# Routed attention on eight cores: rank sums, one-hots and weight loads of the first group in another order

## Chip, cores and metric

The kernel runs on all 8 cores of one Trainium2 chip. Each core computes one of the eight samples of the batch, and no core talks to another. The time of a run is the device time of the slowest core in microseconds (us), lower is better.

## What is computed

The whole function is x + attention stack, then x + routed block. The change lies in the routed block (and in the semaphores of its weight loads), so only that part of the reference stands here, cut down. `n` is 512 tokens, `d` 256, `g` 4 groups, `NQ` 256 queries, `NK` 128 keys, `H` 8 heads of `DH` 64.

```python
q_logits = jnp.einsum('bnd,gd->bgn', x, w_qr)
q_top, q_idx = jax.lax.top_k(q_logits, NQ)
q_scores = jax.nn.sigmoid(q_top)[..., None]
queries = x[bidx, q_idx]
kv_logits = jnp.einsum('bnd,gd->bgn', x, w_kvr)
kv_top, kv_idx = jax.lax.top_k(kv_logits, NK)
kv_scores = jax.nn.sigmoid(kv_top)[:, :, None, :, None]
key_values = x[bidx, kv_idx]
q = jnp.einsum('bgnd,ged->bgne', queries, w_q)
kv = jnp.einsum('bgnd,ged->bgne', key_values, w_kv)
...
attn = jax.nn.softmax(jnp.einsum('bghid,bghjd->bghij', q, k) * DH ** (-0.5), axis=-1)
o = jnp.einsum('bghij,bghjd->bghid', attn, v)
o = jnp.einsum('bgne,gde->bgnd', o, w_out) * q_scores
summed = jnp.zeros_like(x).at[b2, flat_idx].add(flat_o)
counts = jnp.zeros((b, n), x.dtype).at[b2, flat_idx].add(1.0)[..., None]
return jnp.where(counts > 0, summed / jnp.clip(counts, 1e-05), null_token)
```

So each group picks its 256 query tokens and its 128 key tokens by the size of a logit, runs attention with a null key in front, and adds its rows back to the tokens they came from.

## The kernel before

The program has two parts. `phase_dense` (about 0 to 190 us on the slowest core) computes everything up to the logits. `phase_routed` does the routed block, with one hand-written instruction list for each of TensorE (PE), VectorE (DVE), ScalarE (ACT), GpSimd (POOL) and the DMA queue SyncE (SP). Each engine runs its list in order; engines wait for each other on counting semaphores.

Top-k is done by ranking. There are 8 logit rows m = 0 to 7: queries of group 0, keys of group 0, queries of group 1, and so on. For each row four steps are needed:

- `logit_row(m)` (PE, 4 transposes, L1542) spreads the row over all partitions in PSUM.
- `compare(m)` (DVE, 4 instructions of 512, 384, 256 and 128 columns, L1857) writes a 0/1 matrix `not_after` and row sums. There are two such matrices (`AHEAD = 2`), so `compare(m)` waits for the sums of row m-2.
- `earlier_sums(m)` (PE, 1 + 10 small matmuls, L1553 and L1557) adds the matrices up.
- `rank(m)` (DVE, 1 instruction, L1865) gives `place`, the rank of each token.

Two ranked rows give a group its one-hot matrices. `one_hot(dve, n)` makes those of groups 0, 1 and 2 on DVE, `one_hot(pool, 3)` makes group 3's on POOL (8 instructions, L1364 and L1366) and waits for all eight ranks. Group 0 gathers its rows by a matmul with the one-hots. Groups 1 to 3 turn them into token numbers: `indices(n)` is 12 small matmuls on PE (L1600), then a reduction (L1886) and a cast (L1888) on DVE. `gather_rows(n)` on POOL then issues three indirect DMAs (L1399), each for 128 rows of the DRAM table `by_token`. That table is written by one DMA (L1413), once `x2` (the rotated tokens) is done.

The loop `for n in range(G)` runs over groups; in its body the rows of group n+1 are prepared while group n does its attention. The PE's body, in order: `scores(n, 0)`, `scores(n, 1)` (L1664), for group 0 `value_proj(0)` (L1575), for n > 0 `output(n - 1)` (L1723) and for n = 1 `indices(3)`; then `scores(n, 2)`, for n > 0 `scatter(n - 1)` (L1736), `turn_rows(n + 1)` (L1613, transposes of the gathered rows), `scores(n, 3)`, `query_proj(n + 1)` (L1575), `to_keys` (L1674), `key_proj`, `to_keys`, `value_proj(n + 1)`, `place_row(n)` (L1681), `weigh(n)` (L1710). Into the first pass the rank work of rows 4 to 7 and `indices(2)` are slotted by hand.

Waits that matter here: `turn_rows(1, 0)` waits for the three gathers. `scores(1, 0)` writes PSUM bank 0, which still holds the row that `one_hot_back(0)` (DVE, 2 instructions, L1872) reads, so it waits for that. `indices(3)` waits for POOL's one-hots. `scatter(0)` waits for all ranks and for DVE's cast of `indices(3)`.

SP loads `null_v` (1 MB) and then the weights of groups 1 to 3 (`raw`, 1.5 MB each) one behind the other as soon as the phase starts; each load has a semaphore of its own.

Of the kernel before, what the change touches and what calls it, by code (L numbers as in the profile page):

```python
# [73 lines left out]
def phase_dense(nc, t, dr):  # L74


    with ExitStack() as ctx:
# [171 lines left out]
        def _(sp):  # L249
# [23 lines left out]
            for c in range(3):  # L273
                sp.dma_start(t["raw_first"][:, c * ND * E:(c + 1) * ND * E], dr["ws"][0][:, c * ND * E:(c + 1) * ND * E])\
                    .then_inc(t[f"raw0{c}"], 16)
            sp.dma_start(t["wall"][:, :, :], dr["wc"].rearrange("g p n -> p g n")).then_inc(t["wall_loaded"], 16)
# [972 lines left out]
def phase_routed(nc, t, dr):  # L1249

    with ExitStack() as ctx:  # L1251
# [80 lines left out]
        def ws(g, name):  # L1332
# [3 lines left out]
        s = {n: ctx.enter_context(nc.semaphore("c_" + n)) for n in (  # L1336
            "raw1", "raw2", "raw3", "x2_ps", "x2_hi", "x2_lo",
            "gates_act", "gates_dve", "row_ps", "compared", "link", "sums_ps", "place",
# [4 lines left out]
            "hot_t", "sum_ps", "fin")}  # L1343
        for name in ("stored", "raw00", "raw01", "raw02", "wall_loaded"):
            s[name] = t[name]
# [25 lines left out]
        @block.sync  # L1371
        def _(sp):
            sp.dma_start(null_v[:, :, :], dr["nv"].to_broadcast([P, G * E]).rearrange("p (g e) -> p g e", g=G))\
                .then_inc(s["null_v_loaded"], 16)
            for g in range(1, G):
                sp.dma_start(w_raw[g][:, :], dr["ws"][g]).then_inc(s[f"raw{g}"], 16)
            for k in range(NT):

                sp.wait_ge(s["fin"], k + 1)
                sp.dma_start(dr["out"][0, k * P:(k + 1) * P, :], x1[:, k, :]).then_inc(s["stored"], 16)  # L1380
            sp.wait_ge(s["stored"], NT * 16)
# [148 lines left out]
        def _(pe):  # L1530
# [15 lines left out]
            def earlier_sums(m):  # L1546

                pe.wait_ge(s["compared"], NT * (m + 1))
                need(pe, "place", m - 1 if m < EARLY_RANKS else m)
                if m in (4, 7):  # L1550

                    pe.wait_ge(s["index_ready"], (m - 1) // 3)
                pe.matmul(bank(RANK_BANKS[m])[:, 0:NT], from_end[:, :], tile_ends[:, :], start=True, stop=False,  # L1553
# [40 lines left out]
            def indices(n):  # L1594

                pe.wait_ge(s["hot"], 8 * (n + 1))
                pe.wait_ge(s["place"], (4, 7, 8)[n - 1])
                for c in range(3):
                    for k in range(NT):
                        last = pe.matmul(bank(7)[:, 8 + 2 * c:10 + 2 * c], hot_b[:, k, c * P:(c + 1) * P],  # L1600
                                         t["tok"][:, 2 * k:2 * k + 2], start=(k == 0), stop=(k == NT - 1))
                last.then_inc(s["index_ps"], 1)
# [14 lines left out]
            def query_proj(n):  # L1617
                pe.wait_ge(s["xg_ready"], n * 2 + 2)
                pe.wait_ge(s[f"raw{n}" if n else "raw00"], 16)
                for c in range(2):  # L1620
# [6 lines left out]
            def key_proj(n):  # L1627
                pe.wait_ge(s["qT_ready"], n * 2 + 1)
                pe.wait_ge(s[f"raw{n}" if n else "raw01"], 16)
                for e in range(NE):  # L1630
# [13 lines left out]
            def value_proj(n):  # L1644
                pe.wait_ge(s["kT_ready"], 2 * n + 2)
                pe.wait_ge(s[f"raw{n}" if n else "raw02"], 16)
                parts(bank(4), [(xg[:, d, NQ:W2], ws(n, "wv")[:, d, :]) for d in range(ND)]).then_inc(s["v_ps"], 1)
# [130 lines left out]
            for n in range(G):  # L1778
# [30 lines left out]
                scores(n, 2)  # L1809
                if n == 0:  # L1810
                    earlier_sums(5)
                    logit_row(6)
                else:
                    scatter(n - 1)
                for d in range(ND):
                    turn_rows(n + 1, d)
                scores(n, 3)
                query_proj(n + 1)
                if n == 0:
                    earlier_sums(6)  # L1820
                    logit_row(7)
                to_keys(n, 0, 0)
# [5 lines left out]
                if n == 0:  # L1828
                    earlier_sums(7)
                if n:  # L1830
# [4 lines left out]
                place_row(n)  # L1835
                weigh(n)
            output(G - 1)
            scatter(G - 1)

        @block.vector  # L1840
        def _(dve):
# [152 lines left out]
            for n in range(G):  # L1994
# [24 lines left out]
                if more:  # L2019
                    reciprocals(n, 0)  # L2020
                if n == 0:
                    rank(5)
                    compare(6)
                if more:
                    maxima(n, 3)
                    if n == 0:
                        rank(6)
                        one_hot(dve, 2)
                    reciprocals(n, 1)
                else:  # L2030
# [5 lines left out]
                if n == 0:  # L2036
                    indices(2)
                    compare(7)
                    rank(7)
                turned(n, 1)  # L2040
                if more:
                    values(n + 1)
                    one_hot_back(n)
                low_heads(n)
                if not more:
                    one_hot_back(n)
# [5 lines left out]
def build(nc, x, co_d, cr_d, cw_d, wa_d, wm_d, wb_d, bo_d, ws_d, wc_d, null_d, nv_d, out):  # L2052
    dr = dict(x=x, co=co_d, cr=cr_d, cw=cw_d, wa=wa_d, wm=wm_d, wb=wb_d, bo=bo_d, ws=ws_d, wc=wc_d, null=null_d, nv=nv_d, out=out)
    with ExitStack() as ctx:
# [10 lines left out]
        for name, shape in (("wall", [P, G, WC_N]), ("raw_first", [P, WS_N]), ("gate_t", [P, NT, G, 32]), ("null_out", [P, D]),  # L2065
                            ("rest", [P, H * L - G * WC_N - WS_N - NT * P - D])):
            t[name] = ctx.enter_context(nc.sbuf_tensor(name, shape, F32))
        for name in ("stored", "routing_loaded", "wall_loaded", "raw00", "raw01", "raw02"):
            t[name] = ctx.enter_context(nc.semaphore(name))
# [97 lines left out]
```

## Time and profile before

| | us |
|---|---|
| time, three runs | 303.67 median (302.97 to 337.08) |
| profiled execution | 304.51, its slowest core's span 302.6 |
| spans of the eight cores | 294.3 to 302.6 |
| PE busy, core 0 | 281.1 of 302.6 (93%) |
| DVE busy | 182.0 (60%) |
| ACT busy | 143.2 (47%) |
| POOL busy | 96.4 (32%) |

All rows below are of this one profiled execution, and of core 0, its slowest, unless another core is named. A timeline row gives its start, how long it is busy, the engine, the line, the operation, its output and inputs, and how many instructions are merged in it; the bracket behind it is the idle time of the engine before it and what ended that.

### The profile page before, as it was taken

To read this page: it belongs to the slowest core of one execution; us is meant where nothing else is said; L and a number is where in the kernel's file an instruction comes from. 1 tells how busy PE (TensorE), PEld (TensorE's weight loads), DVE (VectorE), ACT (ScalarE), POOL (GpSimd) and SP (SyncE) were. 2 spreads that over 40 slices of the span, in tenths; PEclk is the share of its full clock that TensorE was granted. 3 is DMA by queue.
4 is the path that set the end of the run, shared out by engine and by line. 5 is a ranking of instruction groups with operands and counts; after the bars stand their busy time and mean duration, and the time that the engine had idled before them with its cause. 6 is when DMAs were issued, how large, how long until landed. Compare 5 with 4: busy or idle time off the path is not lost. (4 is left out here: it accounts for less than half of the span.)

```text
span 302.6 us, 4928 instructions; the slowest of 8 cores (294.3 to 302.6 us)
## 1 busy us (share of the span) xinstructions
PE 281.1 (93%) x1812; PEld 212.3 (70%) x1812; DVE 182.0 (60%) x459; ACT 143.2 (47%) x381; POOL 96.4 (32%) x72
## 2 busy tenths in 40 slices
PE   8599959999899999999899999999896999999994
PEld 6346736545454868888797887768676688887784
DVE  4647976777746556544469711587737643746573
ACT  2367665786785142222475722112460264572741
POOL 5426639500000033000026500750517945522200
PEclk9689996999999999999999999799998999999998
DMA  7981230000000093000000000498201000100002
GB/s 154 327 236 50 100 141 0 2 2 1 3 0 0 1 344 145 2 0 0 3 0 0 2 2 0 155 334 347 57 0 44 15 2 18 38 0 0 2 0 72
DMA packets 5431, 19.66 MB, mean 65 GB/s; under 512 B 624, under 2 KB 2416, under 8 KB 4512
## 3 DMA queue, kind: packets, MB, share of 16 engines
q1 hardware_dynamic: 4400, 14.44, 14.4%
q0 software_dynamic: 1008, 4.90, 4.7%
q8 instruction: 15, 0.25, 0.3%
q14 instruction: 8, 0.07, 0.1%
HBM read 18.25 MB, written 1.06 MB: 64 GB/s over the span
## 5 line engine op out<-in xcount | busy, mean ns | idle before, releaser
L966 DVE TENSOR_REDUCE mtok<-ps 128x1 f32<-128x512 f32 x64 | 40.8, 686 | 12.9 <-PE ps L575 12.3
L387 ACT ACTIVATE p_t<-ps 128x512 f32<-128x512 f32 x64 | 34.3, 602 | 15.5 <-PE ps L601 15.4
L601 PE MATMUL ps<-stack_q,stack_k 128*128 128x512 f32 x64 | 26.1, 451 | 3.2 <-DMA stack_q<-mrow 3.0
L575 PE MATMUL ps<-stack_k,stack_q 128*128 128x512 f32 x64 | 25.6, 434 | 0.6 <-DVE mtok L966 0.3
L1462 ACT ACTIVATE p<-ps,fneg 128x129 f32<-128x129 f32 x64 | 22.6, 377 | 6.4 <-DVE fneg L1914 6.4
L1419 POOL TENSOR_TENSOR p<-p,frec 128x1024 f32<-128x1024 f32 x7 | 13.3, 1897 | 36.4 <-DVE frec L1922 36.4
L601 PEld LDWEIGHTS ps<-stack_q,stack_k 128*128 128x128 f32 x64 | 12.5, 202 | 15.3 <-ACT p_t L387 9.9
L1857 DVE SCALAR_TENSOR_TENSOR not_after<-ps,logits,mask_b 128x512 bf16<-128x512 f32 (+3 forms) x32 | 15.5, 546 | 4.9 <-PE ps L1542 4.9
L615 PE MATMUL ps<-p_t,va 128*32 128x512 f32 x128 | 17.0, 604 | 0.4 <-ACT p_t L387 0.3
L1575 PE MATMUL ps<-xg,raw 128*128 128x256 f32 (+1 forms) x96 | 17.1, 331 | 0.0
L575 PEld LDWEIGHTS ps<-stack_k,stack_q 128*128 128x128 f32 x64 | 12.8, 202 | 4.9 <-ACT stack_k L363 1.7
L1575 PEld LDWEIGHTS ps<-xg,raw 128*128 128x128 f32 x96 | 14.5, 191 | 1.6 <-ACT xg L1444 0.5
L1914 DVE TENSOR_REDUCE fneg<-ps 128x4 f32<-128x516 f32 x16 | 10.7, 687 | 6.7 <-PE ps L1664 6.7
L403 ACT ACTIVATE tg<-ps 128x512 f32<-128x512 f32 x8 | 4.8, 598 | 20.5 <-PE ps L672 20.5
L327 POOL TENSOR_TENSOR k_e<-k_pos,k_e 128x768 f32<-128x768 f32 x1 | 1.8, 1837 | 38.9 <-ACT k_e L490 38.9
L1462 ACT ACTIVATION_READ_ACCUMULATOR p<-ps,fneg 128x1 f32 x64 | 13.7, 215 | 0.0
L1054 DVE SCALAR_TENSOR_TENSOR gT<-tg,ps 128x512 f32<-128x512 f32 x8 | 5.5, 688 | 12.9 <-ACT tg L403 12.9
L1524 ACT ACTIVATE oT_hi<-ps 128x512 fp32r<-128x512 f32 x8 | 4.8, 598 | 17.6 <-PE ps L1710 17.6
L1399 POOL DMA_INDIRECT first_rows<-by_token,token_at x9 | 8.8, 978 | 10.5 <-DMA by_token<-p 8.3
L1944 DVE COPY pT<-ps 128x512 f32<-128x512 f32 x14 | 9.2, 684 | 4.6 <-PE ps L1674 4.5
L295 POOL TENSOR_TENSOR small<-small 128x4 f32<-128x4 f32 x2 | 2.1, 1029 | 29.8 <-DVE small L1126 29.8
L361 ACT ACTIVATE stack_q<-ps 64x512 fp32r<-64x512 f32 x16 | 9.4, 590 | 3.4 <-PE ps L552 3.1
(298 smaller groups left out, 753.3 us busy)
## 6 DMA issues: line engine op xcount, KB each, us to landing
raw<-in_ws SPq DMA_DIRECT2D x3, 1536.0 KB, 16.1
mlp_raw<-in_wm POOLq DMA_DIRECT2D x3, 1024.0 KB, 5.4
wall<-in_wc SPq DMA_DIRECT2D x1, 2064.0 KB, 12.5
raw_first<-in_ws SPq DMA_DIRECT2D x3, 512.0 KB, 5.8
wa<-in_wa SPq DMA_DIRECT2D x2, 512.0 KB, 7.9
null_v<-in_nv SPq DMA_DIRECT2D x1, 1024.0 KB, 7.2
wb_raw<-in_wb SPq DMA_DIRECT2D x1, 896.0 KB, 11.9
by_token<-p POOLq DMA_DIRECT2D x1, 528.0 KB, 8.8
```

The costliest lines, as they stand in the source:

```text
L361: act.activation(stack_q[rows, 2 * pair + e, :], bank(SEL_BANKS[pair][0])[rows, :], ACT.Copy)\
L387: act.activation(p_t[:, step % 2, j, :], bank(later_bank(u)), ACT.Exp, scale=0.25)\
L575: pe.matmul(bank(u % 3), stack_q[:, h, c * P:(c + 1) * P], stack_k[:, h // 2, :], start=True, stop=True).then_inc(s["s_ps"], 1)
L601: pe.matmul(bank(later_bank(u)), stack_k[:, h // 2, kt * P:(kt + 1) * P], stack_q[:, h, :], start=True, stop=True).then_inc(s["st_ps"], 1)
L615: last = pe.matmul(bank(6)[STRIP * j:STRIP * (j + 1), :], va[:, kt, 4 * g + j, :], p_t[:, step % 2, j, :], start=(kt == 0), stop=(kt == NT ...
L966: dve.tensor_reduce(mtok[:, c, column:column + 1], bank(u % 3), AX, ALU.max).then_inc(s["smax"], 1)
L1419: pool.tensor_tensor(p[:, c, :, 0:NK], p[:, c, :, 0:NK], frec[:, FH * c:FH * c + FH, None].to_broadcast([P, FH, NK]), ALU.mult).then_inc(s ...
L1462: act.activation(p[:, u // 2, h, :], bank(2 * (u % 2) + a % 2)[:, (a // 2) * S1:(a // 2 + 1) * S1], ACT.Exp, bias=fneg[:, c:c + 1], accum_ ...
L1575: last = pe.matmul(out, a, b, start=(k == 0), stop=(k == len(pairs) - 1))
L1857: dve.scalar_tensor_tensor(not_after[:, m % AHEAD, j, j * P:], bank(ROW_BANKS[m])[:, j * P:], logits[:, j, r:r + 1], mask_b[:, 0:L - j * P ...
L1914: dve.tensor_reduce(fneg[:, 4 * u:4 * u + 4].rearrange("p (c a) -> p a c", a=2), bank(2 * (u % 2), 2).rearrange("p (a n) -> p a n", a=2)[: ...
L1944: dve.tensor_copy(pT[:, 4 * b:4 * b + 4, c * P:(c + 1) * P], bank(2 * c + b).rearrange("p (a n) -> p a n", a=4)).then_inc(s["pT_ready"], 1)
```

## The change

The weights of all groups now count on one semaphore `raw`. SP issues group 1's load at once, group 2's when the table `by_token` has been written and group 1's load has landed, and group 3's when group 2's has landed.

In the first pass of the loop, PE does the sums of row 5 and the logit row 6 behind `turn_rows(1)` and `scores(0, 3)`, the sums of row 6 and the logit row 7 behind `key_proj(1)`, and the sums of row 7 behind `weigh(0)`. DVE does `one_hot(dve, 2)` ahead of `compare(6)`, `rank(6)` behind `indices(2)`, `compare(7)` behind `values(1)` and `rank(7)` behind `low_heads(0)`. The sums of row 6 now wait for `indices(2)` of DVE, since both use PSUM bank 7. No computation is added or removed.

```diff
             for g in range(1, G):
-                sp.dma_start(w_raw[g][:, :], dr["ws"][g]).then_inc(s[f"raw{g}"], 16)
+                if g == 2:
+
+                    sp.wait_ge(s["by_token"], 16)
+                sp.wait_ge(s["raw"], 32 + 16 * g)
+                sp.dma_start(w_raw[g][:, :], dr["ws"][g]).then_inc(s["raw"], 16)
...
                 need(pe, "place", m - 1 if m < EARLY_RANKS else m)
-                if m in (4, 7):
-
-                    pe.wait_ge(s["index_ready"], (m - 1) // 3)
+                if m in (4, 6):
+
+                    pe.wait_ge(s["index_ready"], m // 2 - 1)
...
                 pe.wait_ge(s["hot"], 8 * (n + 1))
-                pe.wait_ge(s["place"], (4, 7, 8)[n - 1])
+                pe.wait_ge(s["place"], (4, 6, 8)[n - 1])
...
                 scores(n, 2)
-                if n == 0:
-                    earlier_sums(5)
-                    logit_row(6)
-                else:
+                if n:
                     scatter(n - 1)
                 for d in range(ND):
                     turn_rows(n + 1, d)
                 scores(n, 3)
+                if n == 0:
+                    earlier_sums(5)
+                    logit_row(6)
                 query_proj(n + 1)
-                if n == 0:
-                    earlier_sums(6)
-                    logit_row(7)
                 to_keys(n, 0, 0)
                 to_keys(n, 0, 1)
                 if n == 0:
@@ -1826,7 +1827,8 @@
                 key_proj(n + 1)
                 pe.wait_ge(s["qT_ready"], n * 2 + 4)
                 if n == 0:
-                    earlier_sums(7)
+                    earlier_sums(6)
+                    logit_row(7)
                 if n:
                     gates_to_rows(n)
                 for c in range(2):
@@ -1834,6 +1836,8 @@
                 value_proj(n + 1)
                 place_row(n)
                 weigh(n)
+                if n == 0:
+                    earlier_sums(7)
...
-                if n == 0:
-                    rank(5)
-                    compare(6)
                 if more:
                     maxima(n, 3)
                     if n == 0:
-                        rank(6)
+                        rank(5)
                         one_hot(dve, 2)
+                        compare(6)
                     reciprocals(n, 1)
                 else:
                     last_probabilities(0)
@@ -2035,13 +2037,17 @@
                     turned(n, 0)
                 if n == 0:
                     indices(2)
-                    compare(7)
-                    rank(7)
+                    rank(6)
                 turned(n, 1)
                 if more:
                     values(n + 1)
+                if n == 0:
+                    compare(7)
+                if more:
                     one_hot_back(n)
                 low_heads(n)
+                if n == 0:
+                    rank(7)
```

Left out of the diff: the renaming of the semaphores where they are declared and waited for (`query_proj`, `key_proj` and `value_proj` of group n wait for `raw` at 48 + 16 n).

The instruction lists of three places follow; the change adds lines to the file, so that the same line has a number higher by 4 in the changed kernel. First TensorE in the first pass, from `scores(0, 2)` on (`ps` is PSUM, `first_rows` holds the gathered rows, `raw_1` the weights of group 1, `xg` its turned rows). Before:

```order
L1664 MATMUL ps<-kT,qT 128x129 x4
L1553 MATMUL ps<-tile_ends,from_end 128x4
L1557 MATMUL ps<-ones_b,not_after 128x1 x10
L1542 MATMUL ps<-co,logits 128x128 x4
L1613 MATMUL ps<-co,first_rows 128x128 x6
L1664 MATMUL ps<-kT,qT 128x129 x4
L1575 MATMUL ps<-xg,raw_1 128x256 x8
```

Changed:

```order
L1668 MATMUL ps<-kT,qT 128x129 x4
L1617 MATMUL ps<-co,first_rows 128x128 x6
L1668 MATMUL ps<-kT,qT 128x129 x4
L1557 MATMUL ps<-tile_ends,from_end 128x4
L1561 MATMUL ps<-ones_b,not_after 128x1 x10
L1546 MATMUL ps<-co,logits 128x128 x4
L1579 MATMUL ps<-xg,raw_1 128x256 x8
```

The 1 + 10 small matmuls of the sums and the 4 transposes of the logit row moved from ahead of the six transposes of the gathered rows to behind them and `scores(0, 3)`.

Second, TensorE at the end of the first pass (`hot_b` are one-hots, `tok` token numbers, `pT` the turned probabilities). Before, from `indices(2)` on:

```order
L1600 MATMUL ps<-tok,hot_b 128x2 x12
L1575 MATMUL ps<-xg,raw_1 128x128 x8
L1553 MATMUL ps<-tile_ends,from_end 128x4
L1557 MATMUL ps<-ones_b,not_after 128x1 x10
L1674 MATMUL ps<-co,p 128x128 x8
L1575 MATMUL ps<-raw_1,xg 128x512 x2
L1681 MATMUL ps<-co,place 128x128 x4
L1710 MATMUL ps<-pT,v 64x256 x8
L1664 MATMUL ps<-kT,qT 128x129 x8
```

Changed, from `key_proj(1)`, the row behind `indices(2)`, on:

```order
L1579 MATMUL ps<-xg,raw_1 128x128 x8
L1557 MATMUL ps<-tile_ends,from_end 128x4
L1561 MATMUL ps<-ones_b,not_after 128x1 x10
L1546 MATMUL ps<-co,logits 128x128 x4
L1678 MATMUL ps<-co,p 128x128 x8
L1579 MATMUL ps<-raw_1,xg 128x512 x2
L1685 MATMUL ps<-co,place 128x128 x4
L1714 MATMUL ps<-pT,v 64x256 x8
L1557 MATMUL ps<-tile_ends,from_end 128x4
L1561 MATMUL ps<-ones_b,not_after 128x1 x10
L1668 MATMUL ps<-kT,qT 128x129 x8
```

The sums behind `key_proj(1)` were those of row 7; now those of row 6 stand there, with logit row 7, and those of row 7 stand behind `weigh(0)` (the row of `pT,v`), directly ahead of the scores of the next pass.

Third, VectorE at the same place, from `compare(7)` (before) and `values(1)` (changed) to the first maxima of the next pass (`v` are the values, `hot_t` the one-hots that put rows back, `oT_lo` the low parts of the heads). Before:

```order
L1857 SCALAR_TENSOR_TENSOR not_after,row_sum<-ps,logits,mask_b 128x512
L1857 SCALAR_TENSOR_TENSOR not_after,row_sum<-ps,logits,mask_b 128x384
L1857 SCALAR_TENSOR_TENSOR not_after,row_sum<-ps,logits,mask_b 128x256
L1857 SCALAR_TENSOR_TENSOR not_after,row_sum<-ps,logits,mask_b 128x128
L1865 TENSOR_TENSOR place<-ps,row_sum 128x4
L1944 COPY pT<-ps 128x4x128 x2
L1902 SCALAR_TENSOR_TENSOR v<-ps,first_rows,null_v 128x512
L1872 TENSOR_SCALAR hot_t<-ps,cr 128x512 x2
L1969 TENSOR_TENSOR oT_lo<-ps,oT_hi 128x512 x2
L1914 TENSOR_REDUCE fneg<-ps 128x2x2 x2
```

Changed:

```order
L1906 SCALAR_TENSOR_TENSOR v<-ps,first_rows,null_v 128x512
L1861 SCALAR_TENSOR_TENSOR not_after,row_sum<-ps,logits,mask_b 128x512
L1861 SCALAR_TENSOR_TENSOR not_after,row_sum<-ps,logits,mask_b 128x384
L1861 SCALAR_TENSOR_TENSOR not_after,row_sum<-ps,logits,mask_b 128x256
L1861 SCALAR_TENSOR_TENSOR not_after,row_sum<-ps,logits,mask_b 128x128
L1876 TENSOR_SCALAR hot_t<-ps,cr 128x512 x2
L1973 TENSOR_TENSOR oT_lo<-ps,oT_hi 128x512 x2
L1869 TENSOR_TENSOR place<-ps,row_sum 128x4
L1918 TENSOR_REDUCE fneg<-ps 128x2x2 x2
```

The four instructions of `compare(7)` moved from ahead of the copies of `pT` to between `values(1)` and `one_hot_back(0)` (`hot_t`), and `rank(7)` (the last row with `place`) from ahead of those copies to behind `low_heads(0)` (`oT_lo`).

## Rows read from the trace of the kernel before

**Rows 1.** Span and mean granted clock, the slowest and the fastest core

```profile
core 0: 302.6 us, clock 0.963
...
core 6: 294.3 us, clock 0.994
```

**Rows 2.** Waits of TensorE: engine, line, what it waited for, us, times, longest

```profile
PE ps L1613 <- DMA first_rows<-by_token,token_at: 1.6, 1, 1.6
PE ps L1600 <- DVE hot_b L1366: 0.8, 1, 0.8
```

**Rows 3.** Timeline of TensorE, 214 to 245 us

```profile
214.91 1.88 PE L1575 MATMUL ps<-raw_first,xg 128*128 128x512 f32 x4
...
217.37 0.17 PE L1553 MATMUL ps<-tile_ends,from_end 3*128 3x4 bf16 x1
...
219.99 0.85 PE L1613 MATMUL ps<-co,first_rows 128*128 128x128 f32 x6 [1.62 <-DMA first_rows<-by_token,token_at]
...
225.12 0.17 PE L1553 MATMUL ps<-tile_ends,from_end 3*128 3x4 bf16 x1
...
225.96 1.04 PE L1674 MATMUL ps<-co,p 128*128 128x128 f32 x8
...
228.14 2.03 PE L1575 MATMUL ps<-xg,raw 128*128 128x128 f32 x16
231.86 0.16 PE L1553 MATMUL ps<-tile_ends,from_end 3*128 3x4 bf16 x1 [1.68 <-DVE not_after L1857]
...
232.21 1.95 PE L1674 MATMUL ps<-co,p 128*128 128x128 f32 x8
233.96 2.71 PE L1575 MATMUL ps<-raw,xg 128*128 128x512 f32 x4
236.50 0.60 PE L1681 MATMUL ps<-co,place 128*128 128x128 f32 x4
...
238.91 1.16 PE L1664 MATMUL ps<-kT,qT 64*128 64x129 f32 x16
...
242.99 0.45 PE L1600 MATMUL ps<-tok,hot_b 128*128 128x2 bf16 x12
...
244.55 0.36 PE L1736 MATMUL ps<-oq_hi,hot_t 128*128 128x256 f32 x1 [0.47 <-issue]
```

**Rows 4.** Timeline of GpSimd, 204 to 244 us

```profile
204.08 0.86 POOL L1413 DMA_DIRECT2D by_token<-p  x1 [0.30 <-POOL p L1411]
213.20 1.06 POOL L1399 DMA_INDIRECT first_rows<-by_token,token_at  x1 [8.26 <-DMA by_token<-p]
...
215.83 0.95 POOL L1399 DMA_INDIRECT first_rows<-by_token,token_at  x1 [0.30 <-issue]
...
227.96 1.90 POOL L1419 TENSOR_TENSOR p<-p,frec 128x1024 f32<-128x1024 f32 x1 [7.52 <-DVE frec L1922]
...
233.78 0.94 POOL L1364 TENSOR_SCALAR hot_b<-cr,place 128x256 bf16<-128x256 f32 x1
...
239.72 1.03 POOL L1387 CAST wo_hi<-wall 128x1024 fp32r<-128x1024 f32 x1
240.83 2.41 POOL L1389 TENSOR_TENSOR wo_lo<-wall,wo_hi 128x1024 fp32r<-128x1024 f32 x1
```

**Rows 5.** DMA issues by line: KB each, median us from issue to landing

```profile
raw<-in_ws SPq DMA_DIRECT2D x3, 1536.0 KB, 16.1
```

**Rows 6.** Timeline of VectorE, 210 to 238 us

```profile
210.16 0.17 DVE L1888 CAST token_at<-token 128x3 uint32<-128x3 f32 x1
...
229.14 0.74 DVE L1888 CAST token_at<-token 128x3 uint32<-128x3 f32 x1
229.79 0.74 DVE L1857 SCALAR_TENSOR_TENSOR not_after<-ps,logits,mask_b 128x512 bf16<-128x512 f32 x1
...
237.37 1.40 DVE L1872 TENSOR_SCALAR hot_t<-ps,cr 128x512 fp32r<-128x512 f32 x2
```

**Rows 7.** TensorE in a stretch of 2 us: us, busy (instructions), granted clock, DMA share, GB/s

```profile
232.00:234.00 2.00, 2.00 (x20) 0.55 0.43 122
```

More of the change, by code:

```diff
@@ L274, in _ @@
                 sp.dma_start(t["raw_first"][:, c * ND * E:(c + 1) * ND * E], dr["ws"][0][:, c * ND * E:(c + 1) * ND * E])\
-                    .then_inc(t[f"raw0{c}"], 16)
+                    .then_inc(t["raw"], 16)
             sp.dma_start(t["wall"][:, :, :], dr["wc"].rearrange("g p n -> p g n")).then_inc(t["wall_loaded"], 16)
@@ L1336, in phase_routed @@
         s = {n: ctx.enter_context(nc.semaphore("c_" + n)) for n in (
-            "raw1", "raw2", "raw3", "x2_ps", "x2_hi", "x2_lo",
+            "x2_ps", "x2_hi", "x2_lo",
             "gates_act", "gates_dve", "row_ps", "compared", "link", "sums_ps", "place",
@@ L1343, in phase_routed @@
             "hot_t", "sum_ps", "fin")}
-        for name in ("stored", "raw00", "raw01", "raw02", "wall_loaded"):
+        for name in ("stored", "raw", "wall_loaded"):
             s[name] = t[name]
@@ L1618, in query_proj @@
                 pe.wait_ge(s["xg_ready"], n * 2 + 2)
-                pe.wait_ge(s[f"raw{n}" if n else "raw00"], 16)
+                pe.wait_ge(s["raw"], 48 + 16 * n)
                 for c in range(2):
@@ L1628, in key_proj @@
                 pe.wait_ge(s["qT_ready"], n * 2 + 1)
-                pe.wait_ge(s[f"raw{n}" if n else "raw01"], 16)
+                pe.wait_ge(s["raw"], 48 + 16 * n)
                 for e in range(NE):
@@ L1645, in value_proj @@
                 pe.wait_ge(s["kT_ready"], 2 * n + 2)
-                pe.wait_ge(s[f"raw{n}" if n else "raw02"], 16)
+                pe.wait_ge(s["raw"], 48 + 16 * n)
                 parts(bank(4), [(xg[:, d, NQ:W2], ws(n, "wv")[:, d, :]) for d in range(ND)]).then_inc(s["v_ps"], 1)
@@ L2067, in build @@
             t[name] = ctx.enter_context(nc.sbuf_tensor(name, shape, F32))
-        for name in ("stored", "routing_loaded", "wall_loaded", "raw00", "raw01", "raw02"):
+        for name in ("stored", "routing_loaded", "wall_loaded", "raw"):
             t[name] = ctx.enter_context(nc.semaphore(name))
```

## The prediction

> **What bounds the kernel now.** I looked first at the spans and clocks of the cores: the slowest core needs 302.6 us at a mean granted clock of 0.963, the fastest 294.3 us at 0.994 [rows 1]. So the cores run the same list, and 8 us between them go with the TensorE clock. The page's busy table then says that TensorE is the engine that sets the pace (281.1 of 302.6 us busy), and the chain that ended last runs over TensorE nearly everywhere. What can be won in one place is therefore what TensorE waits there, no more. The view of waits names two of the waits of the first routed pass: 1.6 us for the gathered rows and 0.8 us for the one-hots of group 2 [rows 2]. The timeline of TensorE puts them in place, and shows a third, 1.68 us for `compare(7)` in front of the sums of row 7 at 231.86, and 0.47 us in front of `scatter(0)` at 244.55 [rows 3].
>
> I take two anchors on TensorE: T, the first transpose of `turn_rows(1)`, at 219.99, and S, the first matmul of `scatter(0)`, at 244.55, hence 24.56 us between them [rows 3]. Behind S nothing is reordered. The change is worth what it does to T, plus what it does to S minus T.
>
> **T: the loads.** TensorE is through with `scores(0, 2)` at 217.37, and from there only the sums of row 5 and the logit row 6 stood ahead of T; the rest was the wait for the gather [rows 3]. The gather was issued at 213.20 because the DMA that writes `by_token`, issued at 204.08, had not landed before; the token numbers were there at 210.33 (210.16 + 0.17) [rows 4, 6]. That write shared the DMA engines with four loads, whose 1.5 MB pieces took 16.1 us in the median from issue to landing [rows 5]. With the loads of groups 2 and 3 held back, only `null_v` and one piece are ahead of it. It helps if it lands within 6.3 us (by 210.4) in place of about 9. I take that it does. Then the token numbers release the gather, at 210.5. The three issues and the landing took 219.99 - 213.20 = 6.8 us [rows 3, 4], so the rows are there at 217.3 and T is 217.4: **-2.6 us**. Bounds: nothing is won if the write stays at 9 us alone (T 219.99); more than 2.6 cannot be won, as `scores(0, 2)` ends at 217.37. The load of group 2 now starts at about 208 and group 3's behind it, so both can run beside the gathers; I put 0.4 us on that, between 0 and 2. The loads themselves are late for nobody: even at 16.1 us each, issued at 210 they land at 226 and 242, and group 2's weights are first read behind S.
>
> The Trainium skill (DMA: Bandwidth & Descriptors, Anatomy of one DMA) gives 2.0 us plus the bytes over 436 GB/s for a transfer from GpSimd that has the engines to itself, which would be about 3.2 us for this 528 KB table, an estimate from that page. By it T comes out the same, since the token numbers are later.
>
> **S minus T, term by term** (all full clock unless said):
> - The sums of row 5 and the logit row 6 now lie behind T. The same pair for the next row takes 225.96 - 225.12 = 0.84 us [rows 3]: **+0.8**. It is part of what T won.
> - The one-hots of group 2 come 3 steps earlier on VectorE. The wait of 0.83 us before `indices(2)` and that of 1.68 us before the sums at 231.86 go [rows 2, 3]. Ends of matmuls overlap the next start by 0.2 us (232.21 + 1.95 against 233.96 [rows 3]), so the real gaps are 0.2 us longer each: **-2.9**.
> - The sums of row 6 wait for the cast of `indices(2)`. It comes behind two copies, and took 0.74 us in place of 0.17 while GpSimd multiplied from 227.96 to 229.86 [rows 4, 6]. Laying the same steps behind T, `key_proj(1)` ends at T + 8.9 and the cast about T + 9.1: **+0.2**, bounds 0 and 0.6.
> - The sums of row 7 (231.86 to 232.21) leave this place: **-0.35** [rows 3].
> - `compare(7)` now stands between `values(1)` and `one_hot_back(0)` on VectorE. Call V the start of `place_row(0)`, 236.50. VectorE was through with the values at 237.37 = V + 0.87 [rows 3, 6]. `compare(7)` took from 229.79 to TensorE's start at 231.86, 2.07 us, or 1.97 on VectorE alone [rows 3, 6]; the two `hot_t` instructions take 1.40 [rows 6]. So `hot_t` is there at V + 4.3, and `scores(1, 0)`, which must not overwrite bank 0 before, starts at V + 4.35. It started at 238.91 = V + 2.4 [rows 3]. The sums of row 7 lie inside this wait: **+1.95**.
> - `rank(7)` now comes behind `low_heads(0)`, two instructions of about 0.65 us each (bound from below 1.2, from above 1.5), so 1.5 us behind `hot_t`. Queued behind that rank is GpSimd's `one_hot(pool, 3)`, eight instructions that took 233.78 to 239.72, 5.94 us [rows 4]. Before, they ended 3.3 us before `indices(3)` wanted them at 242.99 [rows 3, 4]. Now they end 7.5 us behind `hot_t`, while TensorE reaches `indices(3)` 242.99 - 238.91 = 4.08 us behind the start of `scores(1, 0)` [rows 3]: a new wait of 7.5 - 0.1 - 4.1, **+3.3**, bounds 2.9 and 3.7.
> - The wait of 0.47 us before S was for the cast of `indices(3)`, which stood behind work of VectorE that is long done now; some of it stays, since GpSimd's `wo_hi` cast follows its one-hots at once: **-0.3**.
>
> The sum is 0.8 - 2.9 + 0.2 - 0.35 + 1.95 + 3.3 - 0.3 = +2.7. With T: 2.7 - 2.6 = +0.1, and 0.4 to 0.5 for the gathers beside the loads makes **+0.6 us**. In the profiled execution's time that is 304.51 + 0.6 = 305.1; it was 0.8 us above the median of the three runs, so against that median 303.67 + 0.6 = **304.3 us**.
>
> In words: three waits of 4.1 us go, and two new ones of some 1.6 and 3.3 us come, because the last compare and rank, which VectorE did while TensorE stood still, now stand before two things that TensorE needs. On a core where T was not held by the gather the sum is worse (about +2), but the fastest core has 8.3 us to spare [rows 1].
>
> **The clock.** From 232 us the core ran slow: 0.55 of the full clock from 232 to 234 [rows 7], thus mostly at 1.2 GHz, right behind the two waits. Eight transposes took 1.95 us where they took 1.04, four 512-column matmuls 2.71 for 1.88 [rows 3]: with what lies around them the slow stretch cost 1.8 us. My sum keeps one such stretch. The Trainium skill (TensorE: Matmul & The Clock Gate, What's actually happening) says the throttled state is the default and activity releases it. By it the longer waits of this change speak against it; the price is that of the row above.
>
> **Rivals.**
> - *Slow stretch gone.* With the waits before 232 us removed TensorE is fed without a gap from T to the end of `weigh(0)`, and the clock may hold: +0.6 - 1.8 = -1.2, 302.5 us. Against it: the new waits stand close together soon after.
> - *A second slow stretch, slower.* The wait at `indices(3)` is at 3.3 us the longest of the routed part, with 1.6 us of idling 4 us before it. If the clock falls there in addition: +0.6 + 1.8, 306.1 us. It decides if the clock falls behind this wait as it fell behind those before 232 us.
> - *The cast loses its turn, slower.* GpSimd's `wo_lo` subtraction starts 1.1 us behind its last one-hot and takes 2.41 us [rows 4]; the cast of `indices(3)` comes 0.7 us behind it. A cast of the same shape already stood still until GpSimd's instruction ended [rows 4, 6]. If it misses the gap between the two, S comes at 3.6 in place of 1.3 us behind the one-hots: +2.9, 306.6 us. It needs the cast to be 0.4 us later than I think.
> - *The loads don't help, slower.* The write of the table stays slow, or the gathers take 2 us more beside the loads: T stays near 219.99, +2.7 us, 306.4. For it: the write is small pieces, and the gathers have never run beside a load in this trace.
> - *The waits only go.* `indices(3)` and `hot_t` have cover that I don't see: -1.6 - 0.8 - 1.7 = -4.1, 299.6 us. Against it: both waits follow from the order of two lists.
>
> **Chances.** The sum as it stands (303.2 to 305.3) 0.42; slow stretch gone 0.16; second slow stretch 0.18; the cast 0.07; the loads 0.12; the waits only go 0.05. The forecast is that of the likeliest, 304.3. The range 301.5 to 307.0 holds all but the last and the worst of the sums of two rivals. About 2% (6.1 us) is what a measurement of this kernel can tell from no change: faster than 297.6 needs more than all waits removed (0.02); slower than 309.7 needs three rivals at once (0.04); within, 0.94.
>
> **What would show it.** In the changed profile: the wait of `turn_rows(1)` for the gathered rows is near 0, with the gather issued right behind the cast of the token numbers, not behind the table's landing; no wait at `indices(2)`; TensorE waits about 0.6 us for `not_after` ahead of the sums of row 7 and 1 us for `hot_t` ahead of `scores(1, 0)`; it waits about 3.3 us for GpSimd's one-hots at the `indices` of the second pass. The prediction is wrong if that last wait is missing or well under 2 us, if T minus the start of the routed part does not shrink by 2 to 2.6 us on core 0, or if the slowest core has two slow stretches more or fewer than before.

## The result, and the profile after

| | before | changed |
|---|---|---|
| time, median | 303.32 us (302.42 to 337.08, 4 runs) | 311.84 us (308.82 to 313.79, 4 runs) |
| changed over before | 1 | 1.0218, 95% interval 1.0137 to 1.0298 |
| profiled execution | 304.51 us | 313.79 us |
| spans of the cores | 294.3 to 302.6 us | 296.3 to 310.3 us |

The change makes the kernel slower: by 8.5 us in the medians, and by 2.2% or 6.6 us in the ratio. The interval, 1.4% to 3.0%, lies above zero, but it reaches below the 2% from which I call a difference clear. The forecast was 304.3 us, and the range ended at 307.

In some executions, of the kernel before too, the cores of a pair run at a lower clock for a long time; the ratio leaves such executions out, but the profiled one is such, with cores 2 and 3, its slowest, at a granted clock of 0.81 from 254 us to the end. So I read the other six, and core 4 in detail. Spans and clocks of three cores, as in [rows 1]:

```profile
core 1: 296.3 us, clock 0.993
core 2: 310.3 us, clock 0.938
core 4: 305.1 us, clock 0.966
```

The waits of TensorE on core 4 of the changed kernel (engine, line, what it waited for, us in total, times, longest):

```profile
PE ps L1617 <- DMA first_rows<-by_token,token_at: 3.8, 1, 3.8
PE ps L1604 <- POOL hot_b L1366: 3.1, 1, 3.1
```

They answer to [rows 2]. The wait for the gathered rows, which should have gone, is longer. The wait for VectorE's one-hots of group 2 (0.8 us) is gone, and 3.1 us for GpSimd's one-hots of group 3 is new. The timeline of TensorE on the same core shows where they stand:

```profile
216.60 1.51 PE L1617 MATMUL ps<-co,first_rows 128*128 128x128 f32 x6 [3.81 <-DMA first_rows<-by_token,token_at]
...
231.58 0.60 PE L1685 MATMUL ps<-co,place 128*128 128x128 f32 x4
232.11 1.95 PE L1714 MATMUL ps<-pT,v 128*64 128x256 f32 x16
234.48 0.17 PE L1557 MATMUL ps<-tile_ends,from_end 3*128 3x4 bf16 x1 [0.42 <-DVE not_after L1861]
...
235.84 1.16 PE L1668 MATMUL ps<-kT,qT 64*128 64x129 f32 x16 [0.86 <-issue]
...
243.21 0.48 PE L1604 MATMUL ps<-tok,hot_b 128*128 128x2 bf16 x12 [3.13 <-POOL hot_b L1366]
243.62 1.23 PE L1668 MATMUL ps<-kT,qT 64*128 64x129 f32 x8
```

The three new waits at 234.48 (for `compare(7)`), 235.84 (for `hot_t`) and 243.21 (for the one-hots) are there with 0.42, 0.86 and 3.13 us. The wait of 3.13 to 3.16 us for the one-hots stands on all eight cores. The eight score matmuls at 243.62 take 1.23 us, where the same eight took 0.71 at 212.07: half speed. The stretches of 2 us say when (us, busy and instructions of PE, PEld, DVE, ACT and POOL, granted clock, DMA share, GB/s):

```profile
212.00:214.00 2.00, 0.78 (x9) 0.52 (x8) 2.00 (x8) 0.92 (x6) 0.00 (x0) 1.00 0.96 391
214.00:216.00 2.00, 0.00 (x0) 0.00 (x0) 0.35 (x2) 0.00 (x0) 1.56 (x1) 0.95 0.95 363
216.00:218.00 2.00, 1.40 (x6) 1.14 (x6) 0.00 (x0) 0.49 (x1) 0.34 (x1) 0.50 0.03 12
242.00:244.00 2.00, 0.79 (x15) 0.78 (x17) 0.24 (x2) 0.00 (x0) 2.00 (x3) 0.78 0.00 0
244.00:246.00 2.00, 2.00 (x13) 1.77 (x12) 1.27 (x3) 0.00 (x0) 1.91 (x2) 0.50 0.00 0
246.00:248.00 2.00, 2.00 (x11) 2.00 (x11) 1.52 (x7) 0.00 (x0) 0.86 (x2) 0.50 0.00 0
```

Two things are to be seen. TensorE falls to 1.2 GHz at the end of both long waits, at 216 and at 243. And the DMA engines are 0.95 to 0.96 busy for the whole of the wait for the rows, and idle as soon as they have come. What they carry is the load of group 3, and the gathered rows beside it. Timeline of SyncE, with the three loads merged, and of GpSimd, on core 4:

```profile
186.61 22.92 SPq L1380 DMA_DIRECT2D raw<-in_ws  x3
```

```profile
206.52 1.06 POOL L1403 DMA_INDIRECT first_rows<-by_token,token_at  x1 [6.24 <-DVE token_at L1892]
207.88 0.96 POOL L1403 DMA_INDIRECT first_rows<-by_token,token_at  x1 [0.30 <-issue]
209.15 0.95 POOL L1403 DMA_INDIRECT first_rows<-by_token,token_at  x1 [0.30 <-issue]
```

SyncE issues the last load at 186.61 + 22.92 = 209.5, just behind the third gather. From the first gather's issue to the transposes of its rows it is 216.60 - 206.52 = 10.1 us, where it was 6.8 [rows 3, 4]. How much the rows lose depends on how soon the load follows: where SyncE's last issue ended 0.4 to 0.6 us behind the start of the third gather (cores 3, 4, 5 and 7) they took 9.9 to 10.6 us, where it was 1.0 to 1.9 us behind (cores 0, 1, 2 and 6) 7.1 to 8.6.

**A measure by stages.** Since the clock and the dense part vary from core to core, I compare stages of the routed part, each read from the timelines of all eight cores and then averaged: from the first transpose of a logit row to T, from T to S, and from S to the end of the span (T and S as in the prediction). All tables below are of one profiled execution each.

| us, mean of 8 cores | start to T | T to S | S to end | all |
|---|---|---|---|---|
| before | 28.4 | 24.3 | 58.0 | 110.8 |
| changed, first profile | 29.3 | 26.8 | 62.0 (60.1 without cores 2 and 3) | 118.1 (115.9 without them) |
| changed, second profile | 30.4 | 27.5 | 60.2 | 118.0 |

Without cores 2 and 3 two profiles of the same kernel differ by 2.1 us, half of it before T. What follows is compared with the 110.8 us of the kernel before or the 118.0 of the second profile; a difference between single profiles counts only in a stage that the edit can reach.

### The profile page after: what moved, and what is told of

Read it like the earlier page. It is cut to its first block and busy times, and to the rows that moved or that the text cites. A ratio compares the mean times of both kernels' runs of the same rounds, so it can differ in the third digit from the quotient of the medians.

```text
span 310.3 us, 4929 instructions; the slowest of 8 cores (296.3 to 310.3 us)
## 1 busy us (share of the span) xinstructions
PE 286.5 (92%) x1812; PEld 217.2 (70%) x1812; DVE 184.6 (59%) x459; ACT 143.2 (46%) x381; POOL 96.2 (31%) x72
## 5 line engine op out<-in xcount | busy, mean ns | idle before, releaser
L601 PE MATMUL ps<-stack_q,stack_k 128*128 128x512 f32 x64 | 25.6, 442 | 1.8 <-DMA stack_q<-mrow 1.5
L1579 PE MATMUL ps<-xg,raw 128*128 128x256 f32 (+1 forms) x96 | 19.4, 362 | 0.0
L1579 PEld LDWEIGHTS ps<-xg,raw 128*128 128x128 f32 x96 | 16.4, 214 | 1.9
L1668 PE MATMUL ps<-kT,qT 64*128 64x129 f32 x128 | 11.5, 317 | 0.9 <-issue 0.9
L1668 PEld LDWEIGHTS ps<-kT,qT 64*128 64x128 f32 x128 | 9.2, 212 | 3.9 <-issue 2.5
L1448 ACT ACTIVATE xg<-ps 128x384 f32<-128x384 f32 x8 | 3.7, 490 | 17.4 <-PE ps L1617 11.7
```

The lines of the kernel that those rows point to most:

```text
L601: pe.matmul(bank(later_bank(u)), stack_k[:, h // 2, kt * P:(kt + 1) * P], stack_q[:, h, :], start=True, stop=True).then_inc(s["st_ps"], 1)
L1579: last = pe.matmul(out, a, b, start=(k == 0), stop=(k == len(pairs) - 1))
L1668: last = pe.matmul(bank(2 * (u % 2) + hh)[:, b * S1:(b + 1) * S1], qT[rows, e, (u // 2) * P:(u // 2 + 1) * P], kT[rows, e, :], start=True, ...
```

## The experiments

My theory had by then two parts. The load of group 3 beside the gathers makes T late; and the late rank of row 7 makes GpSimd's one-hots late, TensorE stands still for 3 us, and the clock falls behind it. The rival theories were that only the one or only the other matters, and that the clock falls anyway.

The first four runs went to a chip on which the kernel before took 307 to 336 us, so I draw no ratio from them, only the stages. The lowest times were 307.06 us for the kernel before, 306.10 for loads only, 309.09 for order only, 305.27 for the loads behind the gathers and 308.28 for the filler.

**Loads only.** The kernel before, with

```diff
             for g in range(1, G):
+                if g == 2:
+                    sp.wait_ge(s["by_token"], 16)
+                if g > 1:
+                    sp.wait_ge(s[f"raw{g - 1}"], 16)
                 sp.dma_start(w_raw[g][:, :], dr["ws"][g]).then_inc(s[f"raw{g}"], 16)
```

> The kernel before with the weight loads of groups 2 and 3 held back as in the change, and no other edit. My theory: the table lands about 3.5 us after its issue and the gather is issued some 6 us earlier than without it, but its rows land 7 to 10 us after the issue in place of 6.8, because the load of group 3 runs beside it. TensorE's wait for the rows is then between 0 and 3 us, different from core to core, and the time stays within 1 us of before: 302.5 to 305 us. Rival, the loads are harmless: the wait for the rows is gone on all cores and the time falls by 1.5 to 2 us, to 301.5. Rival, the loads are the main cause of the slowdown: 306 us or more.

Measured: start to T 30.1, T to S 25.8, S to end 58.0, in all 113.9 us: 3.1 more than before. That is more than the 1 us of the expectation. T is 1.6 us later in the mean: cores 0 and 1 lie just below the mean of before (28.3 and 28.2 us), the other six 1.5 to 3.0 us above it. Core 5's TensorE waited 3.98 us:

```profile
216.41 1.51 PE L1617 MATMUL ps<-co,first_rows 128*128 128x128 f32 x6 [3.98 <-DMA first_rows<-by_token,token_at]
```

So the loads alone do harm, more than I expected, and part of it is a second effect: behind this wait six of eight cores had a slow stretch, which lies in T to S.

**Order only.** The changed kernel, loads as before (the three waits of TensorE for the weights go by these semaphores again, as they did before):

```diff
             for g in range(1, G):
-                if g == 2:
-
-                    sp.wait_ge(s["by_token"], 16)
-                sp.wait_ge(s["raw"], 32 + 16 * g)
-                sp.dma_start(w_raw[g][:, :], dr["ws"][g]).then_inc(s["raw"], 16)
+                sp.dma_start(w_raw[g][:, :], dr["ws"][g]).then_inc(s[f"raw{g}"], 16)
```

> The changed kernel with the old loads: all three issued at once, each with its own semaphore. My theory, that the order is the main cause: 3.1 us of waiting for GpSimd's one-hots before the indices of the second pass on every core, then a stretch of about 7 us at half the clock on every core; 307 to 309.5 us. Rival, the loads are the main cause: the waits stay as they are, but the time is 304 us or less.

Measured: 28.2, 26.8 and 59.8, in all 114.8 us, 4.0 more than before. The wait before the indices is 3.1 to 3.2 us on all eight cores and each has a slow stretch behind it. So the order alone does harm too. The rival that only the loads matter falls, and so does the one that only the order matters: 3.1 and 4.0 us alone, against 7.2 for both.

**Loads behind the gathers.** The changed kernel, with

```diff
-                    sp.wait_ge(s["by_token"], 16)
+                    sp.wait_ge(s["sorted_rows"], 48)
```

> The changed kernel with the load of group 2 issued behind the landing of the three gathers in place of behind the table. If the loads delay the gather: rows land about 6.8 us after the first issue on all cores, TensorE waits under 1 us for them, and the time is 1.5 to 3 us below the changed kernel's 310, at 307 to 308.5. If the load beside the gather costs nothing: the wait for the rows stays between 1 and 4 us, and the time at 310.

Measured: 26.8, 25.7 and 60.0, in all 112.5 us, 5.5 less than the changed kernel. T is 3.6 us earlier than in its second profile. (Against the first profile without cores 2 and 3 it is 3.4 us in all.) TensorE's wait for the rows is under 0.5 us on seven cores, but 1.49 us on core 7, which I did not expect. On core 4 T comes at 211.31, 6.2 us behind the first issue at 205.12, and TensorE does not wait for the rows at all:

```profile
211.31 0.98 PE L1617 MATMUL ps<-co,first_rows 128*128 128x128 f32 x6
```

**Filler.** The changed kernel, with work that keeps TensorE busy in the wait:

```diff
                 if n == 1:
+                    for i in range(22):
+                        pe.matmul(bank(6)[:, 0:D], wo_hi[:, 0, i % NE, 0:P], wo_hi[:, 0, i % NE, :],
+                                  start=True, stop=True, skip_group_check=True)
                     indices(3)
```

> The changed kernel with 22 extra matmuls of 256 columns on TensorE, about 2.7 us of work, in front of the indices of the second pass, into a PSUM bank that nobody reads at that time; they add nothing to the output. The order of waits stays. If the slow stretch behind that wait comes from the engine standing still: it is gone on most cores, worth about 3.4 us, and the time is 306 to 307.5. If the clock falls there anyway, or the wait's own 3.1 us is all it costs: 310 us, no change.

Measured: 29.1, 26.7 and 58.2, in all 114.1 us, 3.9 less than the changed kernel, with more instructions and the same order. Not all of that is the filler's. It stands 4 us ahead of S, so the 1.9 us behind S are its work and perhaps some of the 0.7 between T and S; the 1.3 us won before T it cannot reach. I had expected 3.4. S to the end is 58.0 to 58.1 on seven cores, as in the kernel before. Core 0 at the place of the wait:

```profile
236.00:238.00 2.00, 2.00 (x18) 1.85 (x16) 0.45 (x1) 1.33 (x8) 2.00 (x4) 1.00 0.00 0
238.00:240.00 2.00, 1.49 (x24) 1.29 (x24) 0.72 (x3) 0.00 (x0) 1.92 (x3) 1.00 0.00 0
240.00:242.00 2.00, 2.00 (x19) 2.00 (x19) 2.00 (x2) 0.00 (x0) 1.99 (x1) 1.00 0.03 8
```

The clock stays at 1.00. Core 3 is the exception: it had slow stretches from 216, 236 and 246 us and lost 6 us between T and S. The one at 236 came right behind the waits for `compare(7)` and `hot_t`, which are 0.41 and 0.86 us there as on the other cores; why the clock fell on this core alone I have not found out. On the other seven the slow stretch behind the one-hots is caused by TensorE standing still.

The next four ran on another chip, beside the kernel before.

**Only rank(7) late.** The kernel before, one line moved:

```diff
                     compare(7)
-                    rank(7)
...
                 low_heads(n)
+                if n == 0:
+                    rank(7)
```

> The kernel before with one line moved on VectorE: rank(7) behind low_heads(0), as in the change. Nothing else. My theory: TensorE waits about 3.1 us for GpSimd's one-hots before the indices of the second pass, S minus T (from the first transpose of the gathered rows to the first matmul of scatter(0)) grows from 23.3 to 26 us at full clock, and from S to the end, 58.0 us before, grows to about 60 by a slow stretch on every core. Over the routed part as a whole +4 to +5 us, mean over cores 115 to 116 us in place of 110.75; about 308 us on a chip where the kernel before takes 303. Rival, the late rank matters only together with the late compare: under 1 us.

Measured: 28.8, 28.7 and 59.9, in all 117.4 us, 6.6 more than before; ratio 1.026 (1.012 to 1.041). On cores 0 and 7, which have no other slow stretch, T to S is 26.5 us (23.3 before at full clock) and S to the end 59.9 and 60.2 (58.0 before): one instruction of 0.16 us, moved, costs 5.3 us there. On core 0:

```profile
PE ps L1600 <- POOL hot_b L1366: 3.5, 1, 3.5
```

```profile
236.00:238.00 2.00, 0.00 (x0) 0.00 (x0) 0.12 (x1) 1.00 (x6) 2.00 (x4) 0.88 0.00 0
238.00:240.00 2.00, 1.41 (x20) 1.33 (x20) 0.41 (x2) 0.00 (x0) 1.91 (x3) 0.50 0.00 0
```

All eight cores show both. The mean is more than my 4 to 5 us, as cores 1 to 6 had a slow stretch before this place as well. The old waits of 0.8 and 1.7 us remain here; five cores had such a stretch in the kernel before, so how much of the rest is the edit's is not shown.

**Old order, loads behind the gathers.** The kernel before with the edit of the first run, but waiting for `sorted_rows` at 48 in place of `by_token`.

> The kernel before with the loads of groups 2 and 3 issued behind the landing of the gathers, no other edit. If the load beside the gather is what made T late: from the start of the routed part to T 26.9 to 27.7 us (28.4 before, 30.1 with the loads behind the table), and 108.5 to 109.5 us for the routed part as a mean over cores; 1 to 2 us faster than before. If holding loads back hurts in itself: 110 us or more.

Measured: 27.9, 23.9 and 58.2, in all 110.0 us; ratio 0.996 (0.990 to 1.001). T is 2.2 us earlier than with the loads behind the table. It did not reach 27 us: the sums of row 5 stand ahead of T here, and on core 0 they now wait 0.65 us for VectorE's `compare(5)`, on core 2 0.78. It is 0.7 us less than before in all, and nothing that the time can tell from before; I had expected 1 to 2 us.

**The changed kernel again.**

> The changed kernel itself once more, beside the three others on the same chip. Start of the routed part to T about 29.3 us, S minus T about 25 us at full clock and up to 28 with a slow stretch in it, S to the end about 60 us, routed part 114 to 117 us as a mean over cores.

Measured: 30.4, 27.5 and 60.2, in all 118.0 us (expected up to 117, with 29.3 to T); 309.70 us median, ratio 1.017 (0.995 to 1.038).

**A better order.** The changed kernel with the loads behind the gathers, and

```diff
                 place_row(n)
-                weigh(n)
                 if n == 0:
                     earlier_sums(7)
+                weigh(n)
...
                 turned(n, 1)
+                if n == 0:
+                    compare(7)
                 if more:
                     values(n + 1)
-                if n == 0:
-                    compare(7)
-                if more:
+                    if n == 0:
+                        rank(7)
                     one_hot_back(n)
                 low_heads(n)
-                if n == 0:
-                    rank(7)
```

> A version that should beat both: the loads of groups 2 and 3 behind the gather, the order of the change up to row 6, but compare(7) on VectorE ahead of values(1), the sums of row 7 on TensorE ahead of weigh(0) and rank(7) on VectorE ahead of one_hot_back(0). Laid out from the changed kernel's trace: GpSimd's one-hots end some 3 us earlier against TensorE, so the wait before the indices of the second pass is about 1 us and not 3.1, the wait for hot_t goes, and no slow stretch follows on most cores. Routed part, mean over cores, 107 to 109 us (before 110.75, changed kernel 116 to 118); 2 to 3 us below the kernel before. Rival: the loads and the order win nothing even so, because the clock falls anyway: 110 us or more.

Measured: 26.9, 22.0 and 58.1, in all 107.0 us: 11 less than the changed kernel and 3.8 less than before. No core had a slow stretch between T and 280 us. The time was 299.84 us in the median, ratio 0.988, but with an interval of 0.970 to 1.005 it could not be told from before. Timed again in five rounds, on a third chip, as were the runs that follow:

> The better version of the run before last once more, timed in five rounds for an interval: 298 to 301 us where the kernel before takes 303 to 304, ratio 0.98 to 0.99; routed part 107 us as a mean over cores.

Measured: 298.34 us median, before 304.40; ratio 0.9815 (0.9754 to 0.9876); stages 26.6, 22.3 and 58.3, in all 107.3. So this version beats the kernel before, and the changed one too, which took 309.70 us in the median on the chip where this version took 299.84. One core (3) had a slow stretch, from 216 us. TensorE on core 4 of this run:

```profile
227.83 0.17 PE L1557 MATMUL ps<-tile_ends,from_end 3*128 3x4 bf16 x1 [0.67 <-DVE not_after L1861]
230.15 1.16 PE L1668 MATMUL ps<-kT,qT 64*128 64x129 f32 x16
234.81 0.45 PE L1604 MATMUL ps<-tok,hot_b 128*128 128x2 bf16 x12 [0.44 <-POOL hot_b L1366]
```

The three waits at the place where 0.42 + 0.86 + 3.13 us stood are 0.67, none and 0.44.

**Better order, old loads.** The same order with all loads issued at once.

> The better order of the run before last (compare(7) ahead of values(1), the sums of row 7 ahead of weigh(0), rank(7) ahead of one_hot_back(0)) with the old loads, all issued at once. It tells how the 11 us between the better version and the changed kernel split. If the order alone carries the most: S minus T 22 us and S to the end 58 us as there, but T 28.2 us behind the start, as with the changed order and the old loads; routed part 108.5 to 110 us. If the order needs the early rows: 112 us or more.

Measured: 27.8, 22.5 and 58.1, in all 108.4 us; ratio 0.994 (0.991 to 0.997). Of the 11 us to the changed kernel the order carries the most, the loads the last 1.1 us of the mean over cores. In the time, which is that of the slowest core, the loads weigh more: 304.40 us before, 301.56 with the order alone, 298.34 with both. Where the rows came late with the old loads (a wait of 1.2 to 2.6 us on five cores), two cores fell into a slow stretch behind the wait.

**Which load.** The changed kernel, with one wait more:

```diff
+                if g == 3:
+                    sp.wait_ge(s["sorted_rows"], 48)
                 sp.wait_ge(s["raw"], 32 + 16 * g)
```

> The changed kernel with group 2's load where the change puts it, behind the table, and only group 3's load behind the gathers. The records showed the rows landing at the end of group 3's load. If that load alone is to blame: from the start of the routed part to T 26.5 to 27.5 us on all cores (30 in the changed kernel, 26.8 with both loads behind the gathers). If group 2's load does the harm too: 28 to 30 us. S minus T and the rest as in the changed kernel, routed part 112 to 114 us in the first case.

Measured: 26.8, 25.7 and 59.5, in all 112.0 us; ratio 1.0058 (1.0021 to 1.0094). T is as early as with both loads behind the gathers. The load of group 2 may run where the change puts it; group 3's alone makes T late.

**Both repairs, order kept.**

> The changed kernel with both repairs that leave its order as it is: the loads behind the gathers and the 22 extra matmuls before the indices of the second pass. If the two causes are separate and add up: T 26.9 us behind the start, S minus T 25.0, S to the end 58.0, so 109.9 us for the routed part as a mean over cores, against 112.5 with the loads alone and 118 without either; and no core with a slow stretch behind 230 us. If the clock falls anyway: 112 us or more.

Measured: 26.6, 25.6 and 58.4, in all 110.5 us; ratio 0.995 (0.991 to 0.998). From 118.0 the loads' repair takes 5.5 us and both take 7.5; the 2.0 us that the filler adds are what it won behind S when it stood alone. The two causes add up, as far as single profiles tell. No core has a slow stretch between T and S, and yet T to S is 25.6 us and not 25.0. With the rows there early the transposes of their second half wait for VectorE's `v` instead, on core 0 for 0.98 us:

```profile
215.50 0.55 PE L1617 MATMUL ps<-co,first_rows 128*128 128x128 f32 x3 [0.98 <-DVE v L1909]
```

## Why the prediction was wrong

The forecast said +0.6 us, the result is +6.6 by the ratio and +8.5 in the medians. Two steps failed, and both lie beyond the sum of work and waits; of the sum's own terms most held.

- **T, "-2.6 us" with "0.4 us, between 0 and 2" for the loads beside the gathers: this is the first step that failed.** The write of the table landed in 3.5 us, as the step supposed, and the gather was released by the token numbers, as it supposed (0.85 us behind the cast, not 0.2). But the rows then took 10.1 us and not 6.8 on core 4 (7.1 to 10.6 over the eight cores), and on average T came 0.9 to 2.0 us later, not 2.6 earlier. On core 0, for which the prediction was made, T minus the start went from 29.1 to 28.4 us, 0.7 in place of 2 to 2.6. I had seen that the loads "can run beside the gathers" and put it at a price with nothing behind it, although [rows 4] held one: a transfer of GpSimd beside these loads had taken 8.3 us and more. The Trainium skill (DMA: Bandwidth & Descriptors, Anatomy of one DMA) gives 3.2 us for the table alone, an estimate from its fit, and the trace agrees, with 3.5 us. The rival "the loads don't help" named the right mechanism for T, the gathers beside the loads, and not the other one that it offered, a slow write of the table.
- **The waits.** The sums of row 7 waited 0.42 us and the scores 0.86 (forecast 0.6 and 1.0), the indices 3.13 (forecast 3.3), and the old waits of 0.83 and 1.68 us are gone. These terms were right within 0.2 us. From T to S at full clock it is 24.96 us (core 1) against 23.32 before (core 6): +1.6, where the sum had +2.7. The two steps in the middle fit: from `place_row(0)` to `scores(1, 0)` +1.86 (sum +1.95), from there to the indices +3.28 (sum +3.3). The first and the last are where the 1.1 us went. From T to `place_row(0)` it is -2.55, where the terms add up to -2.25; the cast of `indices(2)`, +0.2 in the sum, held nobody up. From the indices to S it is -0.95 and not -0.3: the wait ahead of S is 0.92 us at full clock, not 0.47, and all of it is gone. Core 6 before, then core 1 changed, with T at 212.95 and 211.85:

```profile
227.78 0.60 PE L1681 MATMUL ps<-co,place 128*128 128x128 f32 x4
236.27 0.36 PE L1736 MATMUL ps<-oq_hi,hot_t 128*128 128x256 f32 x1 [0.92 <-issue]
```

```profile
224.13 0.60 PE L1685 MATMUL ps<-co,place 128*128 128x128 f32 x4
236.81 0.36 PE L1740 MATMUL ps<-oq_hi,hot_t 128*128 128x256 f32 x1
```

The price of the old slow stretch, 1.8 us, was too high for the same reason: it is 1.7 us up to `place_row(0)`, but 24.56 - 23.32 = 1.24 us up to S, as the wait ahead of S gives the rest back.

- **"My sum keeps one such stretch": the second step that failed.** I had the fall of the clock behind the wait as a rival with a chance of 0.18 and a price of 1.8 us. It came on all eight cores, and on seven it lasted about 7 us, twice what the trace before had at 232 us. Its price from S to the end is 60.1 - 58.0 = 2.1 us, with 1.9 to 3.3 us more between T and S on the six cores whose wait for the rows had drawn a slow stretch too (26.9 to 28.2 us against 24.96). The Trainium skill (TensorE: Matmul & The Clock Gate, What's actually happening) says that activity releases the throttle; the trace agrees, and the filler shows it on seven cores: with TensorE busy in the same wait the clock stays at 1.00.
- **The cast.** It was not lost to GpSimd's subtraction: 0.24 us. The 1.12 us of VectorE's `seen` instruction, 0.17 before, fell beside that subtraction; that it cost TensorE nothing was not tested.
- **The other cores.** "The fastest core has 8.3 us to spare" was true, but all cores lost some 7 us.

Two rivals came true together, and I had priced them one at a time: 306.1 us is 1.8 above the forecast, 306.4 is 2.1 above. Both at once give 304.3 + 1.8 + 2.1 = 308.2 us, beyond my range, or +4.5 us, where the ratio says +6.6. For the 2 us that are still missing there are two candidates, the slow stretches behind the wait for the rows, which no rival had, and the one behind the one-hots, which lasted twice as long as the one I had priced. How they share the 2 us in the slowest core's time is not shown.

## What to carry to other kernels

A step that gives work its slot behind something late must be priced to the last one queued behind it, here one 0.16 us rank on VectorE, eight one-hots on GpSimd, 3 us of TensorE and then its clock. If TensorE will stand still for 3 us once, count a slow stretch on every core as the likely case and not as a rival. If a load is held back for the sake of a small transfer, ask where the held load lands: it must stay behind the next small transfer that TensorE waits for, too.

## What the runs showed of the hardware

- The clock fell behind a wait of 3.1 to 3.5 us on all eight cores in each of the five profiles with that wait at full length on all of them and nothing in it (the changed kernel twice, order only, only rank(7) late, loads behind the gathers). After waits of 0.8 and 1.7 us with 2.4 us of work between them it fell on some cores only (five of eight in the trace before, four of eight with its loads behind the gathers).
- Three gathers of 128 rows took 5.5 us from first issue to a TensorE that waited for them on all eight cores of order only, and 5.4 to 6.8 on the four cores that waited in the trace before; with a 1.5 MB load behind them on the same engines they took 9.6 to 11.1 us in the second profile of the changed kernel, and on core 4 of the first they came in as the engines fell idle, 0.95 busy until 216 us and 0.03 behind it. A 528 KB write of the same queue landed in 3.5 to 4.1 us with the loads held back, and in 6.5 to 10.2 beside them in the trace before.
- The first gather was issued 0.85 us behind the cast that released it (205.67 to 206.52), but 0.3 us behind the landing of the table in the trace before. Why the first takes 0.55 us more is not shown.
